# An adaLN block with windowed top-32 attention on one core: new prologue orders and x layout, and the last pair's chain on VectorE

## The chip, the cores and the metric

One core of a Trainium2 chip. The metric is the time on the device in microseconds. TensorE (PE in the profile), VectorE (DVE), ScalarE (ACT), GpSimd (POOL) and SyncE (SP) each run their own instructions in order and wait for each other by semaphores.

## The reference

x has two batches of 2048 tokens and 128 features. `mod` comes from `silu(c) @ wmod`.

```python
h = layernorm(x) * (1 + ca) + sa
q = relu(h @ enc_q); v = relu(h @ enc_v)          # 8 heads of 16
metric = softplus(base + 0.1 * mlp(means of q))   # per batch, needs q of all 2048 tokens
# per head and token: keys are the last 64 tokens
dist = sqrt(sum((k - q)**2 * metric) + 1e-8)
topd, loc = 32 nearest of the window
infl = exp(-topd) / (sum + 1e-8)
context = infl @ v[loc] + gate * 0.1 * (q / |q|) @ (U @ V)
x = x + ga * ((q * context) @ decoder)
h = layernorm(x) * (1 + cb) + sb
x = x + gb * (real(ifft(fft(h) @ w)) + bias)      # one 128x128 matrix here
```

## The kernel before

The 4096 tokens are 32 *pairs* of 128; `PAIRS` is 32 and `PB` 16. A pair has two *groups* (`n = 2*i + u`), each of 4 tiles of 128 rows (head and token) and 67 keys. `scores` on TensorE makes a group's negated squared distances in PSUM, from keys and norms (`MH`) and from queries that GpSimd multiplied by the metric (`expand`, tile A). ScalarE copies them to S. VectorE then takes the 32 nearest in four rounds of MAX8 and MATCH_REPLACE8 (`take8`, lines 964 and 969): 32 of each in a group. GpSimd subtracts (`distance`), ScalarE does Ln and two Exp (Y), GpSimd multiplies by the marks into a framed tile W (`weigh`, line 481). TensorE transposes W (`weights_t`, line 1103), ScalarE copies it to WT (line 722), and `context` on TensorE (lines 1116 and 1124) sums denominators pD and contexts pC, both in bank 5.

A chain per pair follows. ScalarE: `denominator` (Ln, Exp, two copies). GpSimd: `refined` (three instructions, one Newton step of the reciprocal), `scaled`, `gated` (two), which give O. TensorE: `attention` (line 1142 adds x by a product with the identity, line 1144 multiplies O by the decoder) into bank 7. ScalarE: `residual` (X1 and its sum), `centre`, `spread`, `ln_spread`, `rstd`, `shift`, `normed` (XN2, line 783). TensorE: `normed_t` (line 1151, bank 5, so after the next pair's `denominator`). ScalarE: `modulate` (H2). TensorE: `feed_forward` (line 1166), whose base `result_base` (lines 1158 and 1159) was put in bank 7 before. ScalarE: `result` (OUT). SyncE stores it.

Each engine has a `body(i, e)` for pair i that holds steps of pairs i+2 to i-2, in an order written out by hand; `run` unrolls the first six and the last four and loops over the rest. A step asks `known` whether its pair exists. Before the bodies stands the prologue, by `units` of 512 tokens, four in a batch: `moments1` and `normed1` on VectorE (line 875, four instructions of 128 columns), `turned` (line 1023), `modulated`, `queries` (line 1029 and on ScalarE 602 and 603), then for the metric `hidden`, `metric` and `soft_in`. VectorE's own prologue ends with `normed1(4)` and `normed1(5)`, ahead of its first group; units 6 and 7 are normalised on GpSimd (`centred`, then `normed1` in bodies 0 and 1). In body i < 4 GpSimd also squares unit 4 + i (`squares`). `hidden(1)` and batch 1's metric stand in bodies 3 and 4.

VectorE's orders are:

```python
silu(); moments1(0); moments1(1); normed1(0); modulation()
moments1(2); normed1(1); metric_bias(); moments1(3)
normed1(2); normed1(3); moments1(4); ...; moments1(7)
soft_in(); metric(); normed1(4); normed1(5); run(dve, body)
```

The diff's functions, and those that call them:

Of the kernel before, what the change touches and what calls it, by code (L numbers as in the profile page):

```python
# [17 lines left out]
ALU = mybir.AluOpType  # L18
# [3 lines left out]
B, T, D = 2, 2048, 128  # L22
# [7 lines left out]
GB = 4  # L30
# [38 lines left out]
def build(nc, x, weights, consts, out):  # L69
    ctx = ExitStack()  # L70
    with ctx:
# [92 lines left out]
        OUT = sb("OUT", [P, D])  # L164

# [10 lines left out]
        pY = bank[7][:, 2 * P:3 * P]  # L176

# [3 lines left out]
        consts_loaded = [sem(f"consts_loaded{k}") for k in range(2)]  # L181
        cleared = sem("cleared")
# [91 lines left out]
        stored = sem("stored")  # L274

# [43 lines left out]
        @block.sync  # L319
        def _(sp):  # L320
            for w in range(B * UNITS):
                rows = x[w // UNITS, (w % UNITS) * UNIT:(w % UNITS + 1) * UNIT, :]
                sp.dma_start(X[:, w * UT:(w + 1) * UT, :],
                             rows.rearrange("(k p) d -> p k d", p=P)).then_inc(x_loaded[w], 16)

            def keys(i, e):

                if known(i, PAIRS):
                    cols = bass.ds(column(i, e) - e * RUN, FRAME)
                    need(sp, scores_ready, 2 * i - 2)  # L330
                    sp.dma_start(KQ[:, e], Q[:, cols]).then_inc(keys_loaded[e], 16)
                    sp.dma_start(KN[:, e], Q2[:, cols]).then_inc(keys_loaded[e], 16)

            def frame(i):

                if known(i, PAIRS):
                    need(sp, v_ready, i // 2)
                    sp.sem_inc(frame_free)
                    cols = bass.ds(column(i, 0), FRAME)
                    sp.dma_start(HV[:], HT[:, cols]).then_inc(frame_loaded, 16)  # L340

            def store(k):
                if known(k, PAIRS):
# [12 lines left out]
            frame(0)  # L356
            sp.wait_ge(padded, 3)
            run(sp, body)
            sp.wait_ge(stored, 16 * PAIRS)

        @block.gpsimd
        def _(pool):
# [109 lines left out]
            def weigh(n, e, u):  # L472

                if known(n, 2 * PAIRS):
# [8 lines left out]
            def refined(k):  # L483

                if known(k, PAIRS):
# [8 lines left out]
            def scaled(k):  # L494

                if known(k, PAIRS):
# [4 lines left out]
            def gated(k, e):  # L501

                if known(k, PAIRS):
# [19 lines left out]
            def body(i, e):  # L523
# [3 lines left out]
                if isinstance(i, int) and i < 2:  # L527
                    normed1(B * UNITS - 2 + i)
# [8 lines left out]
                if isinstance(i, int) and i == 0:  # L537
                    feeds()
# [6 lines left out]
            heb_factor()  # L545
            gate_values()
            decoders()
# [3 lines left out]
            squares(3)  # L551
# [11 lines left out]
        def _(act):  # L563
            a = nc.scalar
            early_w, early_c = WEIGHT_COLS["enc_v"][0], CONST_COLS["cos"][0]
            act.dma_start(WE[:, 0:early_w], weights[:, 0:early_w]).then_inc(weights_loaded[0], 16)
# [15 lines left out]
            act.wait_ge(weights_loaded[0], 16)  # L582
# [134 lines left out]
            def weights_t(i, u):  # L717
                n = 2 * i + u
                if known(n, 2 * PAIRS):
                    need(act, wt_ready, n + 1)  # L720
                    need(act, context_ready, i)
                    a.activation(WT[:, :, u].rearrange("p k g h t -> p k (g h t)"), pW[u], ACT.Copy,  # L722
                                 scale=1.0 / TAKEN).then_inc(wt_copied, 1)

            def denominator(k):

                if known(k, PAIRS):
# [25 lines left out]
            def centre(k):  # L753
                if known(k, PAIRS):
# [3 lines left out]
            def spread(k):  # L758
                if known(k, PAIRS):
# [4 lines left out]
            def ln_spread(k):  # L764
                if known(k, PAIRS):
# [3 lines left out]
            def rstd(k):  # L769
                if known(k, PAIRS):  # L770
# [3 lines left out]
            def shift(k):  # L774
                if known(k, PAIRS):
# [3 lines left out]
            def normed(k):  # L779

                if known(k, PAIRS):
# [3 lines left out]
            def modulate(k):  # L785
                if known(k, PAIRS):
                    need(act, xt2_ready, k + 1)
                    b = k // PB
                    a.activation(H2[:], pT, ACT.Identity, bias=mod[:, 3, bass.ds(b, 1)],  # L789
                                 scale=mod[:, 4, bass.ds(b, 1)]).then_inc(h2_ready, 1)  # L790

            def result(k):

                if known(k, PAIRS):
# [3 lines left out]

            def residual(k):
                if known(k, PAIRS):  # L800
# [186 lines left out]

        @block.tensor
        def _(pe):
# [108 lines left out]
            def weights_t(n, e, u):  # L1098
                if known(n, 2 * PAIRS):
                    need(pe, weights_ready, n + 1)  # L1100
                    need(pe, wt_copied, n - 1)
                    for k in range(GB):
                        last = t.transpose(pW[u][:, k], W[:, e, u, k], ident)  # L1103
                    last.then_inc(wt_ready, 1)

            def context(i):

                if known(i, PAIRS):
                    need(pe, wt_copied, 2 * i + 2)
                    need(pe, den_ready, i)  # L1110
# [27 lines left out]
            def attention(k):  # L1138

                if known(k, PAIRS):  # L1140
# [6 lines left out]
            def normed_t(k):  # L1147
                if known(k, PAIRS):
# [4 lines left out]
            def result_base(k):  # L1153

                if known(k, PAIRS):
# [6 lines left out]
            def feed_forward(k):  # L1162

                if known(k, PAIRS):
# [53 lines left out]
            for k in range(3):  # L1218
# [100 lines left out]
```

## Time and profile before

| | |
|---|---|
| median of 3 runs | 390.57 us (390.5 to 390.7) |
| the profiled execution | 389.43 us, span 387.5 us |
| busy, share of the span | PE 76%, DVE 92%, ACT 73%, POOL 73% |
| mean granted clock of TensorE | 0.932 of full |
| HBM read, written | 3.62 MB, 2.10 MB |
| x loads on SP's queue | 8 of 256 KB, median 8.1 us to landing |
| weights and constants on ACT's queue | 4 transfers, 5.0 to 8.2 us to landing |

The span runs from the first to the last instruction of the profiled execution. Busy time is what an engine executed. A wait is named by what released it, and the chain that ended last is followed back from the last instruction.

### The profile page before, as it was taken

The numbers are of one execution on the slowest core, as the hardware profiler recorded it, in microseconds if no ns is written. First come the engines' busy times: TensorE is split into PE (matmuls) and PEld (weight loads), VectorE is DVE, ScalarE is ACT, GpSimd is POOL, SyncE is SP. The second block draws the span as 40 slices with busy tenths as digits, with TensorE's granted clock in tenths as the row PEclk, the third lists the DMA queues.
The fourth block names the chain that finished last, engine by engine and source line by source line (L and its number), as shares of the span: only waits on it lengthen the run. The fifth ranks groups of instructions, "written<-read, shape, count | busy, mean of one in ns | idle before, by whom it ended". The sixth has DMA issues, their size and how long they took to land.

```text
span 387.5 us, 19214 instructions
## 1 busy us (share of the span) xinstructions
PE 295.0 (76%) x6108; PEld 209.3 (54%) x6108; DVE 357.2 (92%) x3175; ACT 282.4 (73%) x990; POOL 282.1 (73%) x456
## 2 busy tenths in 40 slices
PE   7558878868787878787879787876868888878554
PEld 4234546646564656565656565554645565656442
DVE  3876999999999999999999999999999999999930
ACT  3572868889797877786867868787868686878753
POOL 3655699877878786969687877787786868785631
PEclk9897999989999999999998989999999898989865
DMA  8500110201111111111010201111111110110000
GB/s 257 135 1 27 62 39 8 73 26 60 44 62 42 58 41 58 41 46 52 33 54 18 66 35 58 41 58 41 58 41 58 41 41 24 41 51 9 9 9 14
DMA packets 20389, 18.66 MB, mean 48 GB/s; under 512 B 1920, under 2 KB 19968, under 8 KB 20352
## 3 DMA queue, kind: packets, MB, share of 16 engines
q1 hardware_dynamic: 19776, 16.65, 12.9%
q10 hardware_dynamic: 576, 1.52, 1.1%
q8 instruction: 22, 0.36, 0.4%
q14 instruction: 15, 0.12, 0.1%
HBM read 3.62 MB, written 2.10 MB: 15 GB/s over the span
## 4 chain that ended last, share of the span: by engine, by line
DVE 78%; PE 7%; ACT 5%; issue 3%; POOL 3%; DMA 2%; SPq 0%; POOLq 0%; DVEq 0%; another core or an unknown queue 0%; ACTq 0%
DVE R L969 46%; DVE top L964 23%; DVE first L964 8%; DMA X<-x 2%; DVE XN L875 1%; POOL W L481 1%; PE bank L1029 1%; PE bank L1116 1%; PE bank L1103 1%; PE bank L1078 1%; PE bank L1085 1%; ACT WT L722 1%; PE bank L1124 1%; PE bank L1023 1%; ACT Q L602 0%
## 5 line engine op out<-in xcount | busy, mean ns | idle before, releaser
L969 DVE MATCH_REPLACE8 R<-top,R 128x67 f32<-128x67 f32 x768 | 154.7, 214 | 0.0
L964 DVE MAX8 top<-R 128x8 f32<-128x67 f32 x768 | 117.3, 216 | 0.0
L481 POOL TENSOR_TENSOR W<-Y,R 128x268 f32<-128x268 f32 x64 | 48.1, 752 | 51.9 <-DVE R L969 25.1
L461 POOL TENSOR_TENSOR A<-Q,HM 128x512 f32 (+1 forms) x64 | 67.7, 1067 | 6.2 <-PE bank L1085 4.3
L1103 PE MATMUL bank<-CO,W 128*128 128x128 f32 x256 | 41.3, 285 | 32.4 <-POOL W L481 32.4
L969 DVE MATCH_VALUE_LOAD R<-top,R 128x8 f32 x768 | 61.4, 80 | 0.0
L969 DVE MATCH_REPLACE8 R<-first,S 128x67 f32<-128x67 f32 x256 | 51.6, 214 | 0.0
L1103 PEld LDWEIGHTS bank<-CO,W 128*128 128x128 f32 x256 | 28.9, 143 | 39.2 <-issue 25.9
L964 DVE MAX8 first<-S 128x8 f32<-128x67 f32 x256 | 39.2, 216 | 4.2 <-ACT S L610 4.2
L1078 PE MATMUL bank<-KN,MH 128*32 128x268 f32 x480 | 42.0, 423 | 0.0
L1085 PE MATMUL bank<-KQ,A 128*32 128x67 f32 x1920 | 41.3, 227 | 0.2 <-issue 0.2
L722 ACT ACTIVATE WT<-bank 128x512 f32<-128x512 f32 x64 | 38.2, 598 | 4.3 <-PE bank L1103 3.9
L469 POOL TENSOR_TENSOR Y<-first,S 128x268 f32<-128x268 f32 x64 | 40.8, 638 | 0.0
L610 ACT ACTIVATE S<-bank 128x268 f32<-128x268 f32 x64 | 24.7, 386 | 19.7 <-DVE R L969 14.2
L789 ACT ACTIVATE H<-bank,mod 128x128 f32<-128x128 f32 x32 | 14.6, 457 | 31.0 <-PE bank L1151 31.0
L1085 PEld LDWEIGHTS bank<-KQ,A 128*32 128x32 f32 x1920 | 31.0, 111 | 8.4 <-issue 0.8
L1116 PE MATMUL bank<-WT,CO 128*32 128x128 f32 x512 | 24.3, 316 | 8.9 <-ACT WT L722 8.9
L1144 PE MATMUL bank<-DEC,O 128*128 128x128 f32 (+1 forms) x64 | 15.6, 326 | 19.1 <-POOL O L511 19.1
L1124 PEld LDWEIGHTS bank<-WT,V 128*32 128x32 f32 x2048 | 27.8, 123 | 0.3
L704 ACT ACTIVATE Y<-Y 128x268 f32<-128x268 f32 x64 | 27.0, 421 | 1.1
L692 ACT ACTIVATE Y<-Y 128x268 f32<-128x268 f32 x64 | 27.2, 424 | 0.8 <-POOL Y L469 0.8
L698 ACT ACTIVATE Y<-Y 128x268 f32<-128x268 f32 x64 | 27.3, 426 | 0.1
(146 smaller groups left out, 695.9 us busy)
## 6 DMA issues: line engine op xcount, KB each, us to landing
KQ<-Q SPq DMA_DIRECT2D x30, 160.0 KB, 2.1
KN<-Q SPq DMA_DIRECT2D x30, 160.0 KB, 2.1
HV<-HT SPq DMA_DIRECT2D x16, 160.0 KB, 2.1
X<-x SPq DMA_DIRECT2D x8, 256.0 KB, 8.1
out<-OUT SPq DMA_DIRECT2D x32, 64.0 KB, 1.5
CO<-consts ACTq DMA_DIRECT2D x1, 541.5 KB, 7.3
WE<-weights ACTq DMA_DIRECT2D x1, 449.0 KB, 5.0
WE<-weights ACTq DMA_DIRECT2D x1, 433.5 KB, 8.2
```

Of the source, the lines that this page charges most:

```text
L461: g.tensor_tensor(A[:, u].rearrange("p s k (h t) -> p (s k) h t", t=ROWS), q, m.to_broadcast([P, RUNS, NH, ROWS]), ALU.mult).then_inc(expa ...
L469: g.tensor_tensor(Y[:, u], first8[:, u, :, 0:1].to_broadcast([P, GB, SPAN]), S[:, u], ALU.subtract).then_inc(dist2_ready, 1)
L481: g.tensor_tensor(frame, Y[:, u], R[:, u], ALU.mult).then_inc(weights_ready, 1)
L698: a.activation(Y[:, u], Y[:, u], ACT.Exp, scale=0.5).then_inc(chain, 1)
L722: a.activation(WT[:, :, u].rearrange("p k g h t -> p k (g h t)"), pW[u], ACT.Copy, scale=1.0 / TAKEN).then_inc(wt_copied, 1)
L964: v.max(found[:, k], src[:, u, k]).then_inc(top8_found[slot], 1)
L969: v.match_replace(R[:, u, k], found[:, k], src[:, u, k], TAKEN).then_inc(group_taken if r == ROUNDS - 1 else marked[slot], 1)
L1078: t.matmul(pS[u][g * SROWS:(g + 1) * SROWS], signed, spans, start=True, stop=False)
L1085: last = t.matmul(pS[u][g * SROWS:(g + 1) * SROWS, k], A[:, u, g, k], keys[:, start:start + SPAN], start=False, stop=(k == GB - 1))
L1103: last = t.transpose(pW[u][:, k], W[:, e, u, k], ident)
L1116: last = t.matmul(pD[a * PQ:(a + 1) * PQ, :], ones[:, s, :], by_segment[:, :, :, 2 * a + s, :], start=(s == 0), stop=(s == 1))
L1124: last = t.matmul(pC[a * PQ:(a + 1) * PQ, g * PQ:(g + 1) * PQ], V[:, g, s, a * PQ:(a + 1) * PQ], rows[:, :, g, 2 * a + s, :], start=(s == ...
```

## The change

- The host lays x out so that a partition's 512 values of a unit are contiguous (2 KB, before 4 rows of 512 B). The condition vector (2 columns of the weights) is a transfer of its own, first on ScalarE's queue, with its own semaphore; the first Exp waits for it alone.
- TensorE: two warm-up products instead of three; each unit is turned and then multiplied, in order; the first scores come before `turned(4)`, the second before `turned(5)`.
- ScalarE: `queries` and `modulated` alternate in another order, `w1_five` comes later.
- GpSimd: the gates wait for the first four units' normalisation, the decoders go into body 0, `squares(3)` behind the three expansions, `centred(6)` and `centred(7)` into bodies 0 and 1.
- The last group's weights are made on VectorE. Their transposes use banks 2 and 3, half each, and VectorE and ScalarE copy a half each.
- The last pair's chain is on VectorE with tiles and banks of its own: five instructions from pD and pC to OL (with RECIPROCAL for Ln, Exp and the Newton step), batch-norm statistics for mean and variance, then XN2L, H2L and OUTL. ScalarE keeps the copy to X1L, one Ln and one Exp. Pair 30's normed rows are turned into bank 0 and don't wait for a denominator.

```diff
@@ sync @@
-                rows = x[w // UNITS, (w % UNITS) * UNIT:(w % UNITS + 1) * UNIT, :]
                 sp.dma_start(X[:, w * UT:(w + 1) * UT, :],
-                             rows.rearrange("(k p) d -> p k d", p=P)).then_inc(x_loaded[w], 16)
+                             x[w].rearrange("p (k d) -> p k d", k=UT)).then_inc(x_loaded[w], 16)
@@ gpsimd, body @@
                 if isinstance(i, int) and i < 2:
+                    centred(B * UNITS - 2 + i)
                     normed1(B * UNITS - 2 + i)
...
                 if isinstance(i, int) and i == 0:
+                    decoders()
                     feeds()
@@ gpsimd, prologue @@
             heb_factor()
+            pool.wait_ge(xn1_ready, 4)
             gate_values()
-            decoders()
             squares(0)
             squares(1)
             squares(2)
-            squares(3)
...
             expand(1, 1, 0)
+            squares(3)
             heb_matrix()
-            centred(B * UNITS - 2)
-            centred(B * UNITS - 1)
@@ scalar, prologue @@
-            act.dma_start(WE[:, 0:early_w], weights[:, 0:early_w]).then_inc(weights_loaded[0], 16)
+            act.dma_start(WE[:, 0:B], weights[:, 0:B]).then_inc(condition_loaded, 16)
+            act.dma_start(WE[:, B:early_w], weights[:, B:early_w]).then_inc(weights_loaded[0], 16)
...
             rstd_unit(2)
-            w1_five()
+            queries(0)
             modulated(1)
-            queries(0)
             rstd_unit(3)
             a.preload_act_table_set(GELU_TABLE)
+            queries(1)
             modulated(2)
-            queries(1)
+            w1_five()
+            queries(2)
             modulated(3)
-            queries(2)
             queries(3)
@@ scalar, last pair @@
+            def last_residual():
+                act.wait_ge(att_ready, PAIRS)
+                a.activation(X1L[:], pAL, ACT.Copy).then_inc(last_x1, 1)
+                act.wait_ge(last_mv, 1)
+                then(a.activation(lnv2L[:], mv2[:, 1:2], ACT.Ln, bias=1e-5))
+                a.activation(rstd2L[:], lnv2L[:], ACT.Exp, scale=-0.5).then_inc(last_rstd, 1)
@@ vector, after run(dve, body) @@
+            def last_weigh():
...
+                dve.wait_ge(exp_ready, 2 * PAIRS)
+                dve.wait_ge(group_taken, GB * 2 * PAIRS)
+                dve.wait_ge(wt_ready, 2 * PAIRS - 2)
+                v.tensor_tensor(frame, Y[:, u], R[:, u], ALU.mult).then_inc(last_weights, 1)
+            def last_transposed():
+                dve.wait_ge(last_upper, 1)
+                ks = slice(GB // 2, GB)
+                v.tensor_scalar(WT[:, ks, 1].rearrange("p k g h t -> p k (g h t)"), pW[0][:, ks], 1.0 / TAKEN, None,
+                                ALU.mult).then_inc(last_wt_half, 1)
+            def last_context():
+                dve.wait_ge(context_ready, PAIRS)
+                v.tensor_scalar(DENL[:], pD, 1e-8, None, ALU.add).then_inc(last_chain, 1)
...
+                v.reciprocal(RRL[:], DENL[:]).then_inc(last_chain, 1)
...
+                v.tensor_tensor(CRL[:], pC, RRL[:], ALU.mult).then_inc(last_chain, 1)
...
+            def last_norm():
+                dve.wait_ge(last_x1, 1)
+                then(v.bn_stats(stats2[:], X1L[:]))
+                v.bn_aggr(mv2[:], stats2[:]).then_inc(last_mv, 1)
...
+            last_weigh()
+            last_transposed()
+            last_context()
+            last_norm()
+            last_result()
@@ tensor, weights_t @@
+                    if last_group:
+                        pe.wait_ge(last_weights, 1)
+                        pe.wait_ge(wt_copied, n)
+                        for k in range(GB // 2, GB):
+                            last = t.transpose(pW[0][:, k], W[:, e, u, k], ident)
+                        last.then_inc(last_upper, 1)
@@ tensor, prologue @@
-            for k in range(3):
+            for k in range(2):
...
-            turned(0)
-            turned(1)
-            queries(0)
-            turned(2)
-            queries(1)
-            turned(3)
-            queries(2)
-            queries(3)
+            for w in range(UNITS):
+                turned(w)
+                queries(w)
...
+            scores(0, 0, 0)
             turned(4)
-            scores(0, 0, 0)
+            scores(0, 0, 1)
             turned(5)
             feed_matrix()
-            scores(0, 0, 1)
             queries(4)
```

## Rows read from the trace of the kernel before

**Rows 1.** VectorE in order of time: start, us, line, work [idle before <-releaser].

```profile
34.51 0.62 DVE L964 MAX8 first<-S 128x8 f32<-128x67 f32 x4 [3.17 <-ACT S L610]
...
87.89 0.62 DVE L964 MAX8 first<-S 128x8 f32<-128x67 f32 x4 [0.97 <-ACT S L610]
...
371.12 0.22 DVE L969 MATCH_REPLACE8 R<-top,R 128x67 f32<-128x67 f32 x1
```

**Rows 2.** The chain that ended last, prologue: start, us, what.

```profile
1.77 8.96 DMA X<-x
...
12.04 2.35 DVE XN L875 x4
...
18.48 1.28 ACT L672
...
23.80 0.21 ACT Q L603 x2
...
30.36 1.12 PE bank L1023 x4
```

**Rows 3.** VectorE and GpSimd in order of time, prologue.

```profile
12.50 1.36 DVE L875 TENSOR_SCALAR XN<-X,mv,rstd 128x128 f32<-128x128 f32 x1
12.51 1.26 POOL L391 TENSOR_TENSOR gates<-gate_sign,gate_abs 128x512 f32<-128x512 f32 x1
...
27.60 3.73 DVE L875 TENSOR_SCALAR XN<-X,mv,rstd 128x128 f32<-128x128 f32 x8
...
29.97 0.34 DVE L875 TENSOR_SCALAR XN<-X,mv,rstd 128x128 f32<-128x128 f32 x1
```

**Rows 4.** TensorE and GpSimd in order of time, first bodies.

```profile
36.54 1.12 PE L1029 MATMUL bank<-HT,WE 128*128 128x512 f32 x2
...
47.52 0.75 POOL L481 TENSOR_TENSOR W<-Y,R 128x268 f32<-128x268 f32 x1 [2.64 <-ACT Y L704]
...
58.71 0.75 POOL L481 TENSOR_TENSOR W<-Y,R 128x268 f32<-128x268 f32 x1
```

**Rows 5.** DMA queues from 0 to 14 us: packets, MB, share of 16 engines.

```profile
q1 hardware_dynamic: 4281, 2.19, 59.9%
q10 hardware_dynamic: 576, 1.52, 31.0%
```

**Rows 6.** Busy time by stretch: PE, PEld, DVE, ACT, POOL, clock, DMA, GB/s.

```profile
32.00:34.00 2.00, 2.00 (x42) 1.13 (x35) 0.00 (x0) 0.02 (x1) 0.00 (x0) 0.50 0.00 0
60.00:90.00 30.00, 24.62 (x547) 18.31 (x545) 29.02 (x267) 25.41 (x86) 25.36 (x45) 0.94 0.10 35
```

**Rows 7.** VectorE's groups: forms, count | busy us, mean ns | idle.

```profile
L865 DVE BATCH_NORM_STATS2 stats<-X 128x6 f32<-128x128 f32 x32 | 6.8, 275 | 0.1
...
L883 DVE RECIPROCAL silu_c<-silu_c 128x2 f32<-128x2 f32 x1 | 0.2, 166 | 0.0
L884 DVE TENSOR_TENSOR silu_c<-silu_c,WE 128x2 f32<-128x2 f32 x1 | 0.2, 161 | 0.0
```

**Rows 8.** All engines in order of time, tail.

```profile
371.48 0.75 POOL L481 TENSOR_TENSOR W<-Y,R 128x268 f32<-128x268 f32 x1 [0.86 <-issue]
...
373.43 0.60 ACT L722 ACTIVATE WT<-bank 128x512 f32<-128x512 f32 x1 [0.56 <-PE bank L1103]
373.62 0.63 PE L1159 MATMUL bank<-FB,CO 128*128 128x128 f32 x2
...
375.03 0.97 PE L1124 MATMUL bank<-WT,V 128*32 128x32 f32 x64
...
377.04 0.30 PE L1151 MATMUL bank<-CO,XN 128*128 128x128 f32 x1 [1.03 <-ACT DEN L734]
...
377.88 0.49 PE L1166 MATMUL bank<-FF,H 128*128 128x128 f32 x2 [0.55 <-ACT H L789]
...
380.08 0.79 PE L1144 MATMUL bank<-DEC,O 128*128 128x128 f32 x2 [0.85 <-POOL O L511]
...
382.87 0.49 ACT L783 ACTIVATE XN<-X,shift,rstd 128x128 f32<-128x128 f32 x1
```

More of the change, by code:

```diff
@@ L164, in build @@
         OUT = sb("OUT", [P, D])
+        DENL = sb("DENL", [P, P])
+        RRL = sb("RRL", [P, P])
+        CRL = sb("CRL", [P, P])
+        CGL = sb("CGL", [P, P])
+        OL = sb("OL", [P, P])
+        X1L = sb("X1L", [P, D])
+        stats2 = sb("stats2", [P, 6])
+        mv2 = sb("mv2", [P, 2])
+        lnv2L = sb("lnv2L", [P, 1])
+        rstd2L = sb("rstd2L", [P, 1])
+        XN2L = sb("XN2L", [P, D])
+        H2L = sb("H2L", [P, P])
+        OUTL = sb("OUTL", [P, D])
         bank = [ctx.enter_context(nc.psum_tensor(f"bank{k}", [P, 512], F32)) for k in range(8)]
@@ L274, in build @@
         stored = sem("stored")
+        last_weights = sem("last_weights")
+        last_wt_half = sem("last_wt_half")
+        last_upper = sem("last_upper")
+        last_chain = sem("last_chain")
+        last_o_ready = sem("last_o_ready")
+        last_x1 = sem("last_x1")
+        last_mv = sem("last_mv")
+        last_rstd = sem("last_rstd")
+        last_xn2 = sem("last_xn2")
+        last_h2 = sem("last_h2")
+        last_out = sem("last_out")
         LAG = 2
@@ L1099, in weights_t @@
                 if known(n, 2 * PAIRS):
-                    need(pe, weights_ready, n + 1)
+                    last_group = isinstance(n, int) and n == 2 * PAIRS - 1
+                    if last_group:
[4 more added lines that the diff above has]
+                        last.then_inc(last_upper, 1)
+                    else:
+                        need(pe, weights_ready, n + 1)
                     need(pe, wt_copied, n - 1)
-                    for k in range(GB):
+                    for k in range(GB // 2 if last_group else GB):
                         last = t.transpose(pW[u][:, k], W[:, e, u, k], ident)
@@ L1109, in context @@
                     need(pe, wt_copied, 2 * i + 2)
+                    if isinstance(i, int) and i == LAST:
+                        pe.wait_ge(last_wt_half, 1)
                     need(pe, den_ready, i)
@@ L1138, in attention @@
             def attention(k):
-                if known(k, PAIRS):
+                if isinstance(k, int) and k == LAST:
+                    t.matmul(pAL, ident, X[:, k], start=True, stop=False)
+                    pe.wait_ge(last_o_ready, 1)
+                    t.matmul(pAL, OL[:], DEC[:, k // PB], start=False, stop=True).then_inc(att_ready, 1)
+                elif known(k, PAIRS):
                     need(pe, out_ready, k)
@@ L1147, in normed_t @@
             def normed_t(k):
-                if known(k, PAIRS):
+                if isinstance(k, int) and k == LAST:
+                    pe.wait_ge(last_xn2, 1)
+                    t.transpose(pTL, XN2L[:], ident).then_inc(xt2_ready, 1)
+                elif isinstance(k, int) and k == LAST - 1:
+                    need(pe, xn2_ready, k + 1)
+                    t.transpose(pT30, XN2[:], ident).then_inc(xt2_ready, 1)
+                elif known(k, PAIRS):
                     need(pe, xn2_ready, k + 1)
@@ L1153, in result_base @@
             def result_base(k):
-                if known(k, PAIRS):
+                if isinstance(k, int) and k == LAST:
+                    pe.wait_ge(last_x1, 1)
+                    t.matmul(pYL, ident, X1L[:], start=True, stop=False)
+                    t.matmul(pYL, co("row0"), FB[:, k // PB], start=False, stop=False)
+                elif known(k, PAIRS):
                     need(pe, x1_copied, k + 1)
@@ L1162, in feed_forward @@
             def feed_forward(k):
-                if known(k, PAIRS):
+                if isinstance(k, int) and k == LAST:
+                    pe.wait_ge(last_h2, 1)
+                    t.matmul(pYL, H2L[:], FF[:, k // PB], start=False, stop=True).then_inc(y_ready, 1)
+                elif known(k, PAIRS):
                     need(pe, h2_ready, k + 1)
```

76 lines of the change are left out of this document (57 added, 19 removed).

## The prediction

> **What bounds the kernel now.** I read the page's totals first (the table above): VectorE is busy 92% of the span, the others 73 to 76%, so the question is where VectorE does not work. In its order of time it starts its first group of the selection at 34.51 and ends the last of the 64 at 371.34 (371.12 plus 0.22); in between it waits once, 0.97 us ahead of group 10 [rows 1]. A group is 5.25 us of its own work. So three stretches set the time: a prologue of 34.5 us, a middle of 336.8 us that is VectorE alone except for that 0.97 us, and a tail of 16.2 us. The change leaves the selection alone and touches the two ends, and the first bodies' GpSimd queue.
>
> The chain of waits in the prologue [rows 2] runs over x's third unit (landed at 10.73), the normalisation of unit 1, an activation table, the last queries at 24.01, the metric, then normalisation of unit 4 on VectorE and its turning on TensorE at 30.36, and only then the scores of group 0. Why normalisation takes 2.35 us for four 0.34 us instructions is in [rows 3]: one of them lasts 1.36 us beside a GpSimd multiply of 1.26 us; without a GpSimd neighbour it takes 0.34 (start to start 0.26). The eight of units 4 and 5 take 3.73 us beside two expansions. Each GpSimd instruction lets about one of these VectorE instructions through.
>
> The 0.97 us at group 10 matters more than its size. It ends a chain that goes back without slack over GpSimd, ScalarE and TensorE: the weights of group 3 (58.71) start when GpSimd has worked in one piece since the weights of group 1 (47.52); those waited 2.64 us for ScalarE, which had waited for TensorE's queries of unit 4 at 36.54 and what follows them [rows 4]. VectorE therefore can't gain more by group 10 than this chain does, plus 0.97.
>
> **The prologue, up to the metric.** The condition vector gets its own transfer at the head of ScalarE's queue, so the first Exp waits for ScalarE's issues and table load, not for 449 KB. I estimate 4.7 us in place of 5.76, silu ends about 1.0 earlier, and the first statistics are bound by x unit 0 at about 6.1 (landing took at least 5.4 us from an issue at 0.73), before 6.88. Gain 0.8. The contiguous layout makes 2 KB packets of 512 B ones: in the first 14 us 4281 packets of SP's queue took 59.9% of 16 engines, that is 31 ns each, and 576 of about 2.6 KB took 31.0%, 120 ns each [rows 5]. A 2 KB packet is between 93 ns (their rate) and 125; 1024 of them save 0 to 2.1 us. I take it that x unit 2 is no longer awaited (needed by about 9.9, landed at 10.73).
>
> The gates go behind unit 3's normalisation on GpSimd: the normalisation of unit 1 falls from 2.35 to 1.1, gain 1.25. Together n1 ends near 12.4, not 14.39: 2.0 us. From there ScalarE's table load (18.48) follows the statistics of unit 3: about 14.6. After it the new order of TensorE (turn, queries, turn, queries) puts turning unit 3 behind the queries of unit 2: table end 15.85, then 0.75 for Q1, 0.75 for HT2, 1.0 for TensorE, 0.7 Q2, 0.75 HT3, 1.0 TensorE, 0.8 Q3 with short handovers, about 21.85. Before, the same stretch (19.76 to 24.01) was 4.25 long; now about 6.0, so of 3.9 us at the table 1.7 are given back. Gain at the last queries 2.2, bounds 1.0 (x unit 2 no earlier, TensorE at 1.2 GHz through two of the query products, 0.8 each) and 3.2. The third of the warm-up products that is dropped ends in cover: the gate rows wait for silu and weights.
>
> **From the metric to the first group.** Scores no longer wait for turning unit 4: TensorE can begin at metric + 0.05 instead of + 2.7. But VectorE is in order, and still normalises units 4 and 5 ahead of group 0. With one instruction let through per GpSimd instruction it meets two expansions (as before), then the third expansion (1.07), squares of unit 3 (1.04) and three pads and heb_matrix: before these stood behind its last normalisation or behind turning. Its eight instructions end at old time 32.8 instead of 31.33. Group 0 then starts at 32.85 - 2.2 = 30.6, against 34.51: gain 3.9.
>
> **The chain to group 10.** TensorE's queries of unit 4 come after turned(4), the second scores, turned(5) and feed_matrix. On the old clock of the prologue: scores at 27.7 to 30.2 at 1.2 GHz (2.5 us, at a granted clock of 0.50 [rows 6]), unit 4 normalised at 30.4, or 31.8 if the scores were quick and the third expansion follows at once; then 1.1 or 0.7, 1.45, 0.7, 0.45. Queries at 34.1 to 36.3, I take 35.1, against 36.54: gain 1.4 on top of 2.2. GpSimd's body 0 has centring (1.02) and decoders (4 x 0.45) more and two centrings ahead of it less; 2.64 us of idle time ahead of the weights of group 1 [rows 4] hides them. If that cover were gone, they would cost up to 1.8. Body 1 has no such gap: from 47.52 to 58.71 GpSimd is never idle, and centring unit 7 adds 1.02 on the chain. Who is late next: weights of group 3, context 1, scores, weights of group 5, 7, and the scores copy of group 10. Net gain at group 10: 2.2 + 1.4 - 1.0 = 2.6. That is less than VectorE's 3.9 + 0.97, so the chain decides, and VectorE will wait about 2.3 us in groups 5 to 11 where it waited 0.97. Bounds 0.5 and 4.5. The moved pads delay the keys of pair 2, loaded some 5 us ahead of use: nothing.
>
> **The tail.** A VectorE instruction costs 0.16 us at two columns and 0.275 at 128 [rows 7], so 0.9 ns a column; I take 0.28 for 128 and 0.035 to hand over.
> - Weights of the last group on VectorE: 0.04 + 0.40 (268 columns) + 0.05, at TensorE by 371.83. Before, GpSimd began at 371.48 and took 0.75 [rows 8], with TensorE starting at 372.28: 0.45.
> - Splitting the copy of the transposed weights: TensorE does result_base(30) meanwhile, to about 374.05, and the copy ended at 374.03 [rows 8]. Both must shrink, only one does: 0.05.
> - The context ends at 375.56 instead of 376.06 (TensorE's last instruction for it, [rows 8], and its end). Then five VectorE instructions, 5 x 0.315 = 1.58, in place of four on ScalarE and six on GpSimd (to 380.04): O is there at 377.2. TensorE must by then have done pair 30's transpose, wait for ScalarE, its feed-forward (1.33 from 377.04 to 378.37 before [rows 8]) and the residual product (0.22): 377.1. Just hidden; from here on a quicker VectorE would gain nothing. 2.88 with the two above.
> - The attention product takes 0.49 at the high clock, as pair 30's feed-forward did, not 0.79 [rows 8]: 0.3, since the gap that let the clock fall is gone. I count none for the later products.
> - From the residual to XN2: before 2.46 (380.91 to 383.37, where the normalisation ends [rows 8]). Now 0.28 copy, 0.28 statistics, 0.15 aggregate, 0.20 and 0.20 on ScalarE, 0.34, six handovers of 0.03: 1.64. Gain 0.8.
> - H2 and the result on VectorE: 0.34 for 0.46, 0.25 for 0.28: 0.15.
>
> Sum of the tail 4.15. Bounds: 3.0 (reciprocal slow, the clock low) and 4.8 (all products at the high clock).
>
> **RECIPROCAL** has only a two-column row, 166 ns, beside 161 for a multiply on the same tile [rows 7]; columns of eight steps would add 13 ns there, which these rows can't exclude. I take one step, since the row lies nearer to its neighbour than to 174. The Trainium skill (VectorE: DVE Perf Modes, First, the fixed hardware budget) says that reciprocal is an iterative divide with a repeat count of 8. By that its 128 columns would be about 1.1 us, an estimate from that page. For the locked normalisations, the skill (SBUF — State Buffer, SBUF: two separate sides) says that VectorE and GpSimd share a port pair under an exclusive lock for a whole instruction; by that rule the trace agrees, 1.36 beside 1.26 [rows 3].
>
> **The rivals.**
> - Reciprocal at eight steps a column: 7 x 128 x 0.9 ns = 0.8 more on the path, nothing hides it: 384.6.
> - The chain to group 10 does not bind (its ScalarE part finds slack): VectorE's 3.9 + 0.97 count in full, 4.9 instead of 2.6: 381.5. For it: VectorE is the bound elsewhere. Against: no idle time on GpSimd between the two rows of [rows 4].
> - The prologue gives little: x no earlier and TensorE at 1.2 GHz (it has many short gaps there, and [rows 6] show 0.50 after it had nothing to do from 26.2 to 30.4), so 0.8 at the queries, 1.0 at group 10: 385.4.
> - Slower: TensorE stays at 1.2 GHz in the first bodies. It is busy 24.6 of 30 us there [rows 6], 8.6 of a pair's 10.5. A pair of products takes 0.79 at the low clock and 0.49 at the high [rows 8], so the pair would take 13.9, 3.4 more, and from two such pairs on the whole gain of 6.75 is gone: 390.6, and 394.0 with three. Against: the clock was 0.94 there.
>
> **How the numbers follow.** The profiled execution took 389.43 us (span 387.5), 1.14 under the median of 390.57. Gains 2.6 + 4.15 = 6.75: a profiled time of 382.7, and against the median 383.8. Chances: forecast 0.38 (its own range 382.6 to 385.2), slow reciprocal 0.27, chain free 0.15, little prologue 0.17, slower 0.03. Range 381.3 to 386.6: from the free chain to the weak prologue with a slow reciprocal. 0.2% (0.8 us) is about what a measurement of this kernel can tell from no change: faster 0.96, same 0.02, slower 0.02.
>
> **What would show it.** Right: first group at 30 to 31, n1 in 1.1 us, the last queries near 21.9; VectorE waits of 2 to 2.5 us in all between groups 5 and 11; from the last selection to the first product of O about 5.8 us, to the last copy about 10. Wrong: no wait at group 10 (chain free), a RECIPROCAL of over 1 us, x still awaited by VectorE, or clock rows of 0.50 between 10 and 25 us.

## The result, and the profile after it

The changed kernel takes 387.87 us (median of 17 runs, 385.96 to 388.88) against 390.5 us (17 runs, 388.58 to 390.9): a ratio of 0.9946, 95% interval 0.993 to 0.9961. It is faster by 0.5%, where 383.8 us and at most 386.6 us had been predicted. So the prediction was wrong in size by 4.1 us. The runs of one kernel lie 1 to 6 us apart, the slower ones mostly with a lower mean clock of TensorE, so the comparisons below go by ratios against the kernel before on the same chip.

| | predicted | profile after |
|---|---|---|
| profiled execution | 382.7 us | 388.46 us, span 386.6 us |
| mean granted clock | | 0.906 (before 0.932) |
| first group of VectorE | 30.6 | 35.62 (before 34.51) |
| group 10 | 2.6 earlier | 89.55, that is 1.66 later |
| last selection | 2.6 earlier | 373.41, that is 2.07 later |
| last selection to last copy | 10.06 | 11.24 (before 14.21) |

The tail won 2.97 us, the front lost 2.07. VectorE in order of time, against [rows 1] and [rows 2, 3]:

```profile
5.53 0.87 DVE L910 BATCH_NORM_STATS2 stats<-X 128x6 f32<-128x128 f32 x4
...
10.36 1.08 DVE L920 TENSOR_SCALAR XN<-X,mv,rstd 128x128 f32<-128x128 f32 x4
...
29.03 0.22 DVE L950 TENSOR_SCALAR met<-bank,bb 128x1 f32<-128x1 f32 x1 [8.42 <-PE bank L1146]
...
30.43 5.27 DVE L920 TENSOR_SCALAR XN<-X,mv,rstd 128x128 f32<-128x128 f32 x8
35.62 0.61 DVE L1009 MAX8 first<-S 128x8 f32<-128x67 f32 x4
...
89.55 0.62 DVE L1009 MAX8 first<-S 128x8 f32<-128x67 f32 x4 [1.52 <-ACT S L643]
...
373.19 0.22 DVE L1014 MATCH_REPLACE8 R<-top,R 128x67 f32<-128x67 f32 x1
```

Until 12 us the change does more than was forecast: unit 1's normalisation ends at 11.44 instead of 14.39, where 12.4 had been expected. But ahead of the metric VectorE stands for 8.42 us, waiting for TensorE (1.40 before). What TensorE did is in its rows (start, us):

```profile
2.59 3.78 PE L1350 MATMUL bank<-W 128*128 128x512 f32 x4 [2.59 <-POOL W L396]
...
9.13 0.63 PE L1127 MATMUL bank<-CO,XN 128*128 128x128 f32 x4 [0.52 <-DVE XN L920]
10.69 2.07 PE L1133 MATMUL bank<-HT,WE 128*128 128x512 f32 x2 [0.93 <-ACT HT L628]
12.55 1.06 PE L1127 MATMUL bank<-CO,XN 128*128 128x128 f32 x4
14.48 2.07 PE L1133 MATMUL bank<-HT,WE 128*128 128x512 f32 x2 [0.87 <-ACT HT L628]
```

and in the stretches of 2 us (columns as in [rows 6]; the granted clock is the third number from the end):

```profile
8.00:10.00 2.00, 1.23 (x10) 0.94 (x9) 2.00 (x12) 1.56 (x6) 0.28 (x2) 0.97 1.04 400
10.00:12.00 2.00, 1.31 (x2) 0.73 (x3) 1.90 (x12) 0.93 (x3) 0.59 (x3) 0.50 0.73 270
...
30.00:32.00 2.00, 1.38 (x9) 0.33 (x9) 1.96 (x5) 1.46 (x10) 1.54 (x2) 0.50 0.05 12
32.00:34.00 2.00, 1.93 (x37) 1.55 (x36) 2.00 (x5) 0.39 (x1) 1.30 (x2) 0.56 0.00 0
```

The kernel before, for comparison (two of its query products, and one stretch):

```profile
15.34 1.91 PE L1029 MATMUL bank<-HT,WE 128*128 128x512 f32 x2
...
17.68 1.02 PE L1029 MATMUL bank<-HT,WE 128*128 128x512 f32 x2
...
18.00:20.00 2.00, 0.70 (x2) 0.00 (x0) 1.50 (x4) 1.94 (x6) 1.04 (x1) 1.00 0.00 0
```

In the changed kernel the clock is 0.50, so 1.2 GHz, from 10 to 32 us without a break; the kernel before had 1.00 from 18 to 26 us, and 0.50 again from 28 to 34. A cycle of turn, queries, and a wait for ScalarE's HT repeats every 3.8 us; each pair of query products takes 2.07 us, where the four took 1.91, 1.02, 1.08 and 1.13 before. The last queries on ScalarE end at 25.02, 1.0 later than before, and the small products up to the metric, still at 1.2 GHz, lose 1.8 more (VectorE's first metric instruction is at 29.03, against 26.21).

The tail, for comparison with [rows 8]:

```profile
373.51 0.44 DVE L1042 TENSOR_TENSOR W<-Y,R 128x268 f32<-128x268 f32 x1
374.00 0.69 PE L1209 MATMUL bank<-CO,W 128*128 128x128 f32 x2 [0.47 <-DVE W L1042]
...
374.73 0.42 DVE L1048 TENSOR_SCALAR WT<-bank 128x256 f32<-128x256 f32 x1 [0.79 <-PE bank L1209]
...
375.90 1.08 PE L1230 MATMUL bank<-WT,CO 128*32 128x128 f32 x16
...
376.76 1.08 PE L1238 MATMUL bank<-WT,V 128*32 128x32 f32 x64
...
377.91 0.29 DVE L1054 TENSOR_SCALAR DENL<-bank 128x128 f32<-128x128 f32 x1 [2.75 <-PE bank L1238]
378.23 0.95 DVE L1056 RECIPROCAL RRL<-DENL 128x128 f32<-128x128 f32 x1
...
380.22 0.49 PE L1257 MATMUL bank<-DEC,OL 128*128 128x128 f32 x2 [0.71 <-DVE OL L1065]
...
383.52 0.80 PE L1294 MATMUL bank<-FF,H2L 128*128 128x128 f32 x2 [0.51 <-DVE H2L L1081]
384.36 0.29 DVE L1084 COPY OUTL<-bank 128x128 f32<-128x128 f32 x1 [0.89 <-PE bank L1294]
```

The reciprocal takes 0.95 us where 0.28 had been taken. Of the products shown only the attention's (0.49 us) has the length of the high clock; the context's and the feed-forward's have that of the low one.

GpSimd in the first bodies, against [rows 4]:

```profile
47.58 0.76 POOL L513 TENSOR_TENSOR W<-Y,R 128x268 f32<-128x268 f32 x1 [1.63 <-ACT Y L737]
...
49.90 1.05 POOL L452 TENSOR_TENSOR XN<-X,mv 128x512 f32<-128x512 f32 x1
...
59.89 0.75 POOL L513 TENSOR_TENSOR W<-Y,R 128x268 f32<-128x268 f32 x1
```

From the weights of group 1 to those of group 3 it is 12.31 us where it was 11.19; the centring stands between them.

### The profile page after: what moved, and what is told of

It reads as the page before. It is cut to its first block and busy times, and to the rows that moved or that the text cites. A ratio compares the mean times of both kernels' runs of the same rounds, so it can differ in the third digit from the quotient of the medians.

```text
span 386.6 us, 19198 instructions
## 1 busy us (share of the span) xinstructions
PE 299.8 (78%) x6106; PEld 213.4 (55%) x6106; DVE 361.2 (93%) x3187; ACT 279.2 (72%) x978; POOL 278.4 (72%) x449
## 3 DMA queue, kind: packets, MB, share of 16 engines
q10 hardware_dynamic: 720, 1.52, 1.0%
## 5 line engine op out<-in xcount | busy, mean ns | idle before, releaser
L513 POOL TENSOR_TENSOR W<-Y,R 128x268 f32<-128x268 f32 x63 | 47.3, 751 | 51.2 <-ACT Y L737 28.0
L1238 PE MATMUL bank<-WT,V 128*32 128x32 f32 x2048 | 27.5, 211 | 0.0
```

Of the source, the lines that this page charges most:

```text
L513: g.tensor_tensor(frame, Y[:, u], R[:, u], ALU.mult).then_inc(weights_ready, 1)
L1238: last = t.matmul(pC[a * PQ:(a + 1) * PQ, g * PQ:(g + 1) * PQ], V[:, g, s, a * PQ:(a + 1) * PQ], rows[:, :, g, 2 * a + s, :], start=(s == ...
```

## The experiments

Each was timed in 5 rounds beside the kernel before. Three theories stood at the start: TensorE's clock in the prologue eats the gain; GpSimd's centring and squares do; or the tail is smaller than worked out.

### The tail alone

The kernel before with all edits of the last pair and none of the prologue.

> The kernel before with the last pair's chain on VectorE and nothing of the prologue's change. Theory: the tail alone is worth 2.8 to 3.1 us (14.21 us from the last selection to the last copy before, 11.24 after), and the prologue of the changed kernel gives some of it back; expected 387.6, span 384.5, first group at 34.5 as before. Rival: the tail's gain depends on what the prologue does (the clock's phase), and this kernel lands at the changed kernel's time or later, within 0.3 us of it.

386.52 us, ratio 0.9903 (0.9885 to 0.9921), profiled 385.95, where 387.6 had been expected. The first group is at 34.45. The profiled execution is 3.5 us shorter than before (389.43 to 385.95): 2.99 us of it lie behind the last selection (11.22 us to the last copy, before 14.21), which is what the tail is worth, and 0.4 in front of it, where this kernel is that of before. The delivered change, at 0.9946, is slower than its own tail: the prologue's edits together cost 1.4 us by the medians.

### The old order of turnings and queries

```diff
-            for w in range(UNITS):
-                turned(w)
-                queries(w)
+            turned(0)
+            turned(1)
+            queries(0)
+            turned(2)
+            queries(1)
+            turned(3)
+            queries(2)
+            queries(3)
```

and ScalarE's order of before with it; all else as in the changed kernel.

> The changed kernel with only TensorE's and ScalarE's order of turning and queries for units 0 to 3 put back. Theory (clock): the alternation leaves a gap of 0.87 us on TensorE behind each turning, the clock stays at 1.2 GHz from 10 to 33 us, and each query product takes 2.07 us for 1.02. With the old order two pieces of work stand side by side, the clock rises by about 17 us, the last queries end 3 to 4 us earlier than 24.9, the first group starts near 32 instead of 35.6, and the time falls by 2 to 3 us. Rival (serial order): the order costs nothing of itself, x and the statistics bound the start; then the last queries move by less than 0.5 us.

383.28 us, ratio 0.9809 (0.9785 to 0.9832). TensorE starts as slowly (clock 0.50 at 12 to 14 us), but works from 11.91 to 16.07 without a break, and its clock is 0.82 from 14 to 16 us and 1.00 after that; the stretches:

```profile
12.00:14.00 2.00, 2.00 (x6) 1.16 (x6) 1.97 (x12) 0.78 (x1) 0.00 (x0) 0.50 0.24 86
14.00:16.00 2.00, 2.00 (x7) 0.90 (x6) 0.27 (x2) 1.18 (x7) 0.00 (x0) 0.82 0.00 0
16.00:18.00 2.00, 0.73 (x5) 0.42 (x4) 1.97 (x9) 1.99 (x3) 0.82 (x1) 1.00 0.00 0
```

and VectorE and TensorE in this kernel:

```profile
25.09 5.26 DVE L920 TENSOR_SCALAR XN<-X,mv,rstd 128x128 f32<-128x128 f32 x8
30.28 0.61 DVE L1009 MAX8 first<-S 128x8 f32<-128x67 f32 x4
...
32.47 1.02 PE L1133 MATMUL bank<-HT,WE 128*128 128x512 f32 x2
...
78.15 0.62 DVE L1009 MAX8 first<-S 128x8 f32<-128x67 f32 x4 [0.56 <-issue]
...
84.84 0.62 DVE L1009 MAX8 first<-S 128x8 f32<-128x67 f32 x4 [1.37 <-ACT S L643]
```

The front of the kernel is now near the forecast: the last queries end at 21.49 for 21.85, the first group is at 30.28 for 30.6, the waits are 1.9 us in all for 2.3, group 10 is 3.05 us earlier for 2.6. The tail is as short of the forecast as in the changed kernel (11.22 us for 10.06), so that the total also comes near 383.8 is in part luck. With two warm-up products the order of these steps decides 4.6 us by the medians.

### The new order with its gaps filled

```diff
             for w in range(UNITS):
                 turned(w)
+                t.matmul(bank[5][:, :], W[:, 0, 0, 0],
+                         W[:, 0, 0].rearrange("p k c -> p (k c)"), start=True, stop=True)
                 queries(w)
```

> The changed kernel with one product of 512 columns of zeros on TensorE between each turning and its queries (four in all, into a bank that nobody reads), where TensorE otherwise waits 0.87 us. Theory (clock): the granted clock is 1.0 from 12 us on, the query products take 1.0 us, the last queries end near 21.9 and the first group starts near 32: 2.5 to 3 us faster than the changed kernel. Rival (serial order): the fillers only stand in the way, at 1.7 us each at the low clock where the gap is 0.87, and the last queries come 2 to 3 us later than 24.9.

383.4 us, ratio 0.9836 (0.9797 to 0.9874), level with the old order within the intervals; the clock is 1.00 from 8 to 24 us, the first group at 30.29:

```profile
13.91 1.28 ACT L704 ACT_TABLE_LOAD   x1
...
21.30 0.20 ACT L636 ACTIVATION_READ_ACCUMULATOR Q<-bank 128x1 f32 x1
...
22.00:24.00 2.00, 1.66 (x12) 1.43 (x12) 0.26 (x2) 1.52 (x2) 0.00 (x0) 1.00 0.00 0
```

The new order stays and only idle time of TensorE is taken away, so it is the clock that costs. This is the kernel in which the forecast step can be seen at the clock that it assumed: table load at 13.91 (14.6 forecast), last queries at 21.50 (21.85). It also shows what the new order is worth there. The old order loads the table at 15.96 and ends its last queries at 21.49, so the new one gives all its lead of 2.05 us back: at the high clock it costs nothing and gains nothing.

### Squares and centring ahead of the metric

The changed kernel with `squares(3)`, `centred(6)` and `centred(7)` put back before the metric on GpSimd:

```diff
-                    centred(B * UNITS - 2 + i)
...
+            centred(B * UNITS - 2)
             squares(2)
+            centred(B * UNITS - 1)
+            squares(3)
```

> The changed kernel with GpSimd's centring of units 6 and 7 and the squares of unit 3 in its idle 8.1 us ahead of the metric, instead of behind the expansions and in bodies 0 and 1. Theory (the moved centring lies on the chain to group 10): the wait ahead of groups 10 and 14 falls from 1.8 to about 0.6 us, and the eight normalisations of units 4 and 5, which lose two of the GpSimd neighbours that hold them up, take 3.7 us for 5.27; together 1.0 to 1.8 us faster. Rival: both lie off the path that TensorE at 1.2 GHz sets, and the time does not move by 0.5 us.

384.22 us, ratio 0.9848 (0.9808 to 0.9888), its runs from 382.59 to 387.35, with one more at 388.35 that median and ratio leave out. The clock is 0.50 from 12 to 34 us here too (0.56 from 10 to 12). Group 10 comes at 87.64 with a wait of 0.16 instead of 89.55 with 1.52: the centring did stand on the chain, and one GpSimd instruction fewer beside the normalisations makes them 4.60 us instead of 5.27. With the old order of TensorE as well:

> The old order of turning and queries, and GpSimd's queue packed ahead of the metric: gates behind the normalisation of unit 1 (their second half behind unit 2's), then squares 0 to 2, centring of 6 and 7, squares 3. Nothing but the last expansion and heb_matrix stands beside VectorE's normalisations, and body 1 has no centring. Theory (GpSimd's order costs what the chain to group 10 lost): the waits ahead of groups 8 and 10 fall from 1.9 to about 0.5 us, the eight normalisations take 4.6 for 5.26 us, and group 10 starts about 1.3 us earlier than the 84.84 of the old-order kernel; time 381.9 to 382.3. Rival: the added work of 2.1 us ahead of the metric makes the expansions late by 0.5 us or more, and the time stays within 0.4 us of 383.3.

382.67 us, ratio 0.9818 (0.9789 to 0.9847): level with 383.28 within the intervals. In this kernel the gates' steps also wait for two and three normalised units instead of four. In the profiles, from the weights of group 1 to those of group 3 it is 11.21 us instead of 12.32, so 1.11 for a centring of 1.06, and group 10 is at 83.86 instead of 84.84. And with products of 512 zero columns, two behind `turned(0)`, two behind `metric(0)` and one behind the first scores:

> As e5, with products of zeros on TensorE in three of its gaps: two behind the turning of unit 0, two behind the metric, one behind the first scores. Theory (clock): the granted clock stays at 1.0 through the first scores (0.50 from 26 to 31 us in the old-order kernel), so the queries of unit 4 come 1 us earlier and group 10 with them: 0.5 to 1 us faster than e5. Rival: VectorE's normalisations, held up by GpSimd, set these scores' successors, and the gain is under 0.3 us.

381.79 us, ratio 0.9802 (0.9774 to 0.9831), which the intervals don't tell from the kernel without these products. In the profile the first group is at 29.11, and VectorE does not wait once between its selections.

### The early scores undone

Old order of turnings, and `scores(0, 0, 0)` back behind `turned(4)`, the second behind `feed_matrix`.

> The old-order kernel with the first scores back behind turning unit 4, and the second behind turning unit 5. Theory: the early scores are worth 1.4 us on the chain to group 10 (my term of the sum), so this kernel is 1 to 1.5 us slower than 383.3 and its first group starts near 32. Rival: VectorE is held up by GpSimd in either order, GpSimd's third expansion then comes later and stands less in VectorE's way, and the time moves by less than 0.5 us.

385.25 us, ratio 0.9886 (0.9848 to 0.9923), so 0.8% slower than the old order with early scores. VectorE's normalisations take 3.73 us again, but it then waits 3.19 us and starts group 0 at 32.33 instead of 30.28. The trade that the prediction worked out (one instruction let through per GpSimd instruction, 1.5 us more on VectorE, and still 2 us won) is real.

### Without the reciprocal

```diff
-                v.reciprocal(RRL[:], DENL[:]).then_inc(last_chain, 1)
+                v.tensor_copy(RRL[:], DENL[:]).then_inc(last_chain, 1)
```

Old order; the last pair's contexts are multiplied by their sum, not divided, to take the time of the one instruction away.

> The old-order kernel with a copy in the place of the last pair's RECIPROCAL, so that the last pair's contexts are scaled by the sum in place of its inverse. Theory: the RECIPROCAL takes 0.95 us where another instruction of 128 columns takes 0.29; without it O comes 0.65 us earlier and meets TensorE just as it is done with pair 30: 0.5 to 0.65 us faster. Rival: TensorE's work on pair 30 hides most of it, and the gain is under 0.3 us.

382.45 us, ratio 0.9809 (0.9773 to 0.9845), beside 383.28 us. In the profile:

```profile
374.75 0.23 DVE L1056 COPY RRL<-DENL 128x128 f32<-128x128 f32 x1
```

0.72 us less than the reciprocal, and from the last selection to the last copy 10.51 instead of 11.22: all of it is on the path. The total is too noisy to show 0.7 us: the ratio is that of the old order with the reciprocal, 0.9809.

### The new order alone, and the warm-up

The kernel before with the new order of turnings and queries on TensorE and ScalarE and nothing else:

> The kernel before with only the new order of turnings and queries on TensorE and ScalarE. Theory (the cycle of turning, queries and a wait for ScalarE keeps TensorE at 1.2 GHz): the granted clock is 0.5 in most of 12 to 28 us, the query products of 512 columns take about 2.07 us instead of 1.02 to 1.12, the last queries end 2 to 3 us later than 24.0 us, the first group starts 1 to 3 us later than 34.5 us, and the time is 391.5 to 394 us, slower by 1 to 3.5 us. Rival (the order itself is harmless, the low clock comes from the other edits of the prologue): clock 1.0 from 18 us as before, time within 0.7 us of 390.3.

393.95 us, ratio 1.0111 (1.0079 to 1.0143): 1.1% slower. But its profiled execution was its fastest (389.94 us, the others 391.86 to 395.57), and there the clock is 1.00 from 10 to 24 us. So the loss is there, and the profile of this run doesn't show it. The changed kernel with the third warm-up product back told more:

```diff
-            for k in range(2):
+            for k in range(3):
```

> The changed kernel with three warm-up products instead of two. Rival (the dropped warm-up product lets the clock fall at 10 us): the clock is 1.0 from 10 us on, the last queries end at about 22 us and the time is near 383.5 us. Theory (the cycle with its gaps decides, not what came ahead of it): the clock is 0.5 again from 10 to 12 us on, and the time is 387.9 us, within 1 us.

384.6 us, ratio 0.988 (0.9848 to 0.9913). My theory fails here and the rival is right: with TensorE at work until 10.5 us, the same cycle runs at the high clock.

```profile
10.00:12.00 2.00, 0.84 (x6) 0.60 (x6) 1.87 (x14) 1.88 (x6) 0.40 (x1) 1.00 0.78 301
...
22.00:24.00 2.00, 1.86 (x18) 1.71 (x17) 0.00 (x0) 1.50 (x6) 0.00 (x0) 1.00 0.00 0
```

```profile
9.92 0.63 PE L1127 MATMUL bank<-CO,XN 128*128 128x128 f32 x4
11.71 1.13 PE L1133 MATMUL bank<-HT,WE 128*128 128x512 f32 x2 [1.16 <-ACT HT L628]
```

So the new order can run at either level: here the gaps are 1.07 to 1.59 us and the clock stays at 1.00, in the changed kernel they are 0.87 us and it stays at 0.50. Between these two kernels what happens before 10 us picks the level. That it is no rule shows in two more kernels:

> The kernel before with two of the change's edits only: the new order of turnings and queries, and two warm-up products instead of three. New theory, after the run with three warm-up products: the shorter warm-up lets the granted clock fall near 10 us, and the new order, which never keeps TensorE at work for longer than three microseconds there, does not bring it back; each edit alone costs little. Then: clock 0.5 from about 10 us to over 30 us, queries of 2.07 us, the first group 2 to 4 us later than 34.5 us, the time 392.5 to 396 us. Rival one (the order alone is enough, 393.95 us in the run with three products was already its whole cost): the time within 0.7 us of 394. Rival two (both need the other edits of the prologue): within 1 us of 390.

394.71 us, ratio 1.0105 (1.0055 to 1.0154). Its profile shows what the one above did not:

```profile
12.00:14.00 2.00, 1.38 (x2) 0.00 (x0) 2.00 (x4) 0.68 (x4) 1.84 (x3) 0.50 1.12 277
...
30.00:32.00 2.00, 0.86 (x4) 0.55 (x3) 0.54 (x3) 0.59 (x4) 0.00 (x0) 0.50 0.00 0
```

```profile
16.34 2.08 PE L1029 MATMUL bank<-HT,WE 128*128 128x512 f32 x2 [0.87 <-ACT HT L595]
...
39.21 0.62 DVE L964 MAX8 first<-S 128x8 f32<-128x67 f32 x4 [3.18 <-ACT S L610]
```

Queries of 2.08 us with the same 0.87 us gap, and a first group 4.7 us later. But the time is that of the new order with three products (ratios 1.0105 and 1.0111), as the first rival had it: in the kernel before the order alone makes the whole loss, and the dropped product adds nothing that can be measured. In this execution TensorE was at work until 10.70 us with no gap over 0.33 us, and the clock was 0.50 from 12 us all the same. So work until 10.5 us does not by itself keep the level.

> The changed kernel with the old order of turnings and queries and three warm-up products. New theory: with the old order the clock comes back by itself within one query pair, so the third product is worth at most the 0.8 us that the first query pair takes longer at the low clock, less what the longer warm-up delays: 382.5 to 383.5 us, beside 383.3 us with two products. Rival (the warm-up decides in any order): 381.5 us or less.

384.4 us, ratio 0.9854 (0.9816 to 0.9892), where 382.5 to 383.5 had been expected: the third product gives nothing in the old order. Its profile shows 0.50 from 12 to 18 us, though TensorE was at work until 10.87.

| ratio to before | old order | new order |
|---|---|---|
| changed kernel, two warm-up products | 0.9809 | 0.9946 |
| changed kernel, three | 0.9854 | 0.988 |
| kernel before, two | not run | 1.0105 |
| kernel before, three | 1 | 1.0111 |

The order costs 1.1 and 1.4% in two of the three comparisons that can be made, and 0.3%, which the intervals don't tell from nothing, in the changed kernel with three products.

### Everything, with the tail's gaps filled too

The kernel of 381.79 us, with products of zeros in the tail: one of 512 and one of 256 columns in pair 30's attention, ahead of the last weights' transposes, and one of 384 columns behind each of the last pair's two bases, in a bank that is free by then.

> Old order, squares and centring ahead of the metric, zero products in the prologue's gaps (as in the kernel that took 381.8 us), and zero products of 128 columns in TensorE's gaps of the last pair's chain as well. If the low clock costs there as it does in the prologue: the two attention products that took 1.08 us each take 0.6 to 0.8, the last 128-column products 0.49 instead of 0.80, and the time falls by 1 to 2 us, to about 380.3 us. Rival (the fillers themselves stand in the way, or the clock does not come back in so short a time): 381.5 to 382.5 us, no gain.

379.05 us, ratio 0.9732 (0.9705 to 0.976), 2.7% faster than before and the best of all; 380.3 had been expected. The two products of the last context, and the last of all:

```profile
366.65 0.64 PE L1233 MATMUL bank<-WT,CO 128*32 128x128 f32 x16 [0.16 <-ACT WT L759]
367.12 0.77 PE L1241 MATMUL bank<-WT,V 128*32 128x32 f32 x64
...
373.39 0.49 PE L1307 MATMUL bank<-FF,H2L 128*128 128x128 f32 x2 [0.50 <-DVE H2L L1084]
```

0.64, 0.77 and 0.49 us, where the same kernel without them took 1.08, 0.95 and 0.80; from the last selection to the last copy 9.41 us instead of 11.12. Of the 2.7 us between the medians that is 1.7; in the prologue the clock is 1.00 from 20 to 24 us in this profile, where the kernel without the tail's products had 0.71 and 0.50.

## Why the prediction was wrong, point by point

The miss is 5.76 us of the profiled execution (388.46 for 382.7): 4.67 in front of the last selection, 1.18 in the tail, less 0.09 around the span and in rounding.

- **The failed step: the new order of TensorE gives back only 1.7 us, with the last queries at 21.85.** They ended at 25.02. The working took 1.0 us for each unit's query products, the length at the high clock, and priced the low clock as a bound of two, 0.8 each. All four ran at 1.2 GHz and took 2.07 us, and what followed up to the first scores was as slow: 3.17 us are lost by the last queries and 1.81 more by the metric, together the 5.0 us by which the first group was late (35.62 for 30.6). With the gaps filled the same order had its last queries at 21.50, so the sum was right at the clock that it assumed. That those kernels took 383.3 and 383.4 us, against 383.8, is in part luck, since their tails are 1.2 us longer than forecast and group 10 comes 0.5 us sooner. The rival that held a low clock in the prologue named the mechanism but gave it 385.4 us, since it took 0.8 us at the queries and 1.0 at group 10 for it. "Clock rows of 0.50 between 10 and 25 us" was the mark given for a wrong prediction, and that is what came.
- **The dropped warm-up product "ends in cover".** As time on the path it does. What it did to the clock was not weighed: TensorE runs out of work at 8.6 instead of 10.5 us, and with the product back the changed kernel takes 384.6 us. In the kernel before, with the new order, dropping it changed nothing.
- **Condition vector and x.** The first statistics began at 5.53 (6.1 predicted, as bound by x unit 0; the quickest x load took 2.7 us to landing, not 5.4 as before), and x unit 2 is no longer awaited. In the first 14 us SP's queue moved 1296 packets in 44.1% of the 16 engines' time, 76 ns each, below the 93 to 125 of the prediction. Unit 1 was normalised 0.96 us sooner than forecast, but the table load was at 14.78 for 14.6, as it stands behind the first query products, which were slow.
- **Unit 1 without a GpSimd neighbour**: 1.08 for 1.1. **Eight normalisations beside more GpSimd instructions**: 5.27 us for 5.2; the run with one fewer took 4.60, the run with late scores 3.73.
- **Centring on the chain**: 1.02 predicted, 1.11 measured between the weights of groups 1 and 3. **The chain decides, not VectorE**: it does, wait 1.9 in the old order for 2.3; the rival of a free chain is out.
- **The tail**: 2.97 of 4.15. The lower bound had been 3.0, for a slow reciprocal and a low clock. The first steps up to the context's end gave 0.29 for 0.50: 0.35 for 0.45 at the first transpose, nothing for 0.05 from the split copy, and the context products took 0.06 longer; the reciprocal cost 0.67 too much; the attention product gave its 0.3 (0.49 us); residual to XN2 0.7 for 0.8; H2 and the result 0.02 for 0.15, as reads from PSUM take 0.41 and 0.29. "Just hidden" was right: without the reciprocal TensorE takes O up with no idle time.
- **RECIPROCAL**: one step per column was wrong. The rival with eight steps had 0.8 us more, and the runs show 0.67 to 0.72; 6.3 ns a column is about seven times the 0.9 ns of the other instructions. My choice between two readings of one two-column row (166 ns) was no evidence. The rule of the Trainium skill (VectorE: DVE Perf Modes, First, the fixed hardware budget) had spoken for the rival, and the trace goes its way: 0.95 us at 128 columns, somewhat less than the 1.1 us estimated from that page.
- **Slower, by a low clock in the first bodies**: the clock was 1.00 again from 34 us, so it did not happen.

What stays open: why runs of one kernel differ by up to 6 us. The 17 runs of the changed kernel fall into seven of 385.96 to 386.86 us, at a mean clock of 0.918 to 0.927, and ten of 387.79 to 388.88 us, at 0.900 to 0.909. The profile is one of the ten, so the low clock up to 32 us is seen in these; the other seven are still 2.7 us or more above the old order's 383.3. The kernel before falls into two in the same way (388.58 to 389.48, and 390.47 to 390.9). The new order alone had 1.00 in the profiled execution and a mean clock of 0.903 to 0.920 in the others, which speaks for a level picked anew in each, but only one execution is profiled. Nor is it shown why the third warm-up product, good for 3.3 us with the new order in the changed kernel, gives nothing with the old one, nor in the kernel before. No run takes x's layout, the condition vector and the gates' wait apart.

## What to carry to other kernels

When an edit makes a busy engine alternate with another in a tight cycle, work the cycle out at both clock levels, and ask which level it starts in and whether it holds it; here one cycle kept either, and the changed kernel took 387.87 us at the low one, 384.6 and 383.4 at the high one. A product of zeros in a gap is cheap to try and in the tail won 1.7 us; one more at the start helped in one kernel of three. Where the runs spread, one profile is not enough: that of the new order alone was its fastest execution and did not show the loss that the other five had. A price read off a two-column row is little more than that of the start-up: for an operation that may take several steps per element, measure the size that is used before counting on it.

## What the runs showed of the hardware

- TensorE stayed at a granted clock of 0.50 while busy 2.9 of every 3.8 us (10 to 24 us of the changed kernel), and at 1.00 while busy 6.02 of 11 us (with the third warm-up product, 10 to 21 us). The Trainium skill (TensorE: Matmul & The Clock Gate, A second HAM failure mode: psum-queue depth-cycling) tells of a kernel whose frequent short idle times made the clock swing between its levels; here it did not swing but stayed low for 22 us.
- From 22.07 to 28.99 TensorE had no idle time at all in the changed kernel, and the granted clock was 0.50 throughout. In the old-order kernel it was at work from 11.91 to 16.07 without a break, and the clock was 0.50 from 12 to 14 us, 0.82 from 14 to 16 and 1.00 after.
- RECIPROCAL on VectorE: 954 ns at 128 fp32 columns, 165 at 2, so 6.3 ns a column, where a multiply goes from 160 to 291.
- VectorE's 128-column instructions take 0.29 us reading PSUM or two tiles, and 0.41 with a per-partition scale and shift from PSUM.
